# Fewer filler products on TensorE, and eight early loads that read slices of one DRAM tensor

**Profiler page.** How to read it: one execution, slowest core, us unless ns; L and a number is a source line. 1 busy time by engine, 2 the same in 40 slices (tenths; PEclk the granted TensorE clock), 3 DMA queues, 4 the chain that set the end, 5 groups by cost and what they waited for, 6 DMA issues and landing times.

```text
span 237.9 us, 5851 instructions; the slowest of 8 cores (236.4 to 237.9 us)
## 1 busy us (share of the span) xinstructions
PE 208.1 (87%) x2088; PEld 136.3 (57%) x2088; DVE 143.5 (60%) x635; ACT 148.9 (63%) x530; POOL 20.5 (9%) x61
## 2 busy tenths in 40 slices
PE   7988998889998888899999897988889989987881
PEld 3545565446674566565765564545569656545541
DVE  0076775677886788676757766847630577357332
ACT  2138977148969577688777841558449759419740
POOL 8000011100111011000000123110200000010011
PEclk9999999999999999999999999999999999999998
DMA  6999999960000000000000000000000000000000
GB/s 104 268 312 276 331 325 331 342 229 4 0 3 1 3 1 3 0 3 0 4 4 0 0 4 0 1 3 1 3 0 3 0 0 3 1 3 0 4 0 21
DMA packets 3490, 15.40 MB, mean 65 GB/s; under 512 B 512, under 2 KB 2176, under 8 KB 2560
## 3 DMA queue, kind: packets, MB, share of 16 engines
q1 hardware_dynamic: 3456, 14.97, 20.7%
HBM read 14.90 MB, written 0.07 MB: 63 GB/s over the span
## 4 chain that ended last, share of the span: by engine, by line
PE 38%; ACT 29%; DVE 17%; issue 9%; POOL 4%; DMA 1%; POOLq 0%; SPq 0%; DVEq 0%; ACTq 0%
ACT probs L1151 20%; PE scores L872 7%; PE turned L891 6%; ACT probs_t L1163 6%; PE mixed L911 6%; PE chain_ps L933 4%; PE turned L823 3%; DVE probs L1250 3%; PE scores L933 3%; POOL rstd L813 3%; PE scores L1052 2%; DVE stats L1274 2%; PE turned L1054 2%; DVE X L1301 2%; PE scores L857 2%
## 5 line engine op out<-in xcount | busy, mean ns | idle before, releaser
L1151 ACT ACTIVATE probs<-probs,minus_max 128x256 f32<-128x256 f32 (+1 forms) x176 | 85.3, 488 | 28.1 <-DVE minus_max L1250 28.0
L891 PE MATMUL turned<-ident_in,probs 128*128 128x128 f32 x336 | 47.1, 278 | 2.9 <-ACT probs L1151 2.4
L891 PEld LDWEIGHTS turned<-ident_in,probs 128*128 128x128 f32 x336 | 36.4, 141 | 12.3 <-issue 8.4
L823 PE MATMUL turned<-filler 128*128 128x384 bf16 x183 | 39.5, 343 | 1.4 <-POOL filler L786 1.2
L1163 ACT ACTIVATE probs_t<-turned 128x512 f32<-128x512 f32 (+1 forms) x63 | 33.2, 557 | 6.8 <-PE turned L891 6.8
L1151 ACT ACTIVATION_READ_ACCUMULATOR probs<-probs,minus_max 128x1 f32 x176 | 33.2, 189 | 0.0
L1250 DVE CUSTOM_DVE_ANT_0 probs<-scores,bias 128x256 f32<-128x256 f32 x64 | 23.2, 420 | 9.5 <-PE scores L872 9.5
L823 PEld LDWEIGHTS turned<-filler 128*128 128x128 bf16 x183 | 18.0, 103 | 13.1 <-issue 5.0
L1261 DVE COPY probs_t<-turned 128x512 f32<-128x512 f32 (+1 forms) x25 | 16.9, 677 | 9.4 <-PE turned L891 9.3
L809 POOL TENSOR_TENSOR variance<-moments,eps 128x1 f32<-128x1 f32 x21 | 4.1, 194 | 211.9 <-DVE moments L1276 211.9
L823 PE MATMUL mixed<-filler 128*128 128x384 bf16 x98 | 21.4, 326 | 0.0
(11 more groups left out here) (221 smaller groups left out, 293.8 us busy)
## 6 DMA issues: line engine op xcount, KB each, us to landing
bias<-in_bias SPq DMA_DIRECT2D x4, 2048.0 KB, 29.0
w_l<-in_w_l SPq DMA_DIRECT2D x2, 1024.0 KB, 14.7
rows<-in_rows SPq DMA_DIRECT2D x1, 1728.0 KB, 16.3
rows<-in_rows SPq DMA_DIRECT2D x1, 448.0 KB, 6.6
w_l<-in_w_l SPq DMA_DIRECT2D x1, 384.0 KB, 15.6
w_l<-in_w_l SPq DMA_DIRECT2D x1, 320.0 KB, 5.1
w_l<-in_w_l SPq DMA_DIRECT2D x1, 192.0 KB, 5.0
w<-in_w SPq DMA_DIRECT2D x1, 192.0 KB, 17.2
```

The costliest lines, as they stand in the source:

```text
L823: pe.matmul(warm_bank[bank], filler[:, 0:P], filler[:, :], start=bank != MIXED_BANK, stop=True, skip_group_check=True)
L891: last = pe.transpose(turned[:, half, q * S + c * P:q * S + (c + 1) * P], probs[gi % 2][:, 2 * half + q, c * P:(c + 1) * P], ident[:, :])
L1151: last = act.activation(out, out, ACT.Exp, bias=minus_max_of(a, s, m, slice(pos, pos + 1)), scale=-1.0, accum_out=sums[s][:, head(a, m, po ...
```

**Starting point.**

| | before |
|---|---|
| time, median of 3 runs | 239.59 us |
| profiled execution | 239.67 us, span of its slowest core 237.9 us |
| spans of the eight cores | 236.4 to 237.9 us |
| mean granted TensorE clock of the cores | 0.993 to 1.000 |
| TensorE busy | 208.1 us (87%), 2088 products, 301 of them fillers of `keep_warm` |
| VectorE, ScalarE, GpSimd busy | 143.5, 148.9, 20.5 us |
| bytes read over the span | 14.9 MB, nearly all in the first 53 us |

**Task.**

```python
def layer(x, ctx):                      # four variants, L0 to L3
    x = layernorm(x + self_attention(x))        # L0, L1, L3: 16 heads of 8
    x = layernorm(x + cross_attention(x, ctx))  # L0, L1, L3: 16 heads; L2: 8 heads of 16
    return layernorm(x + mlp(x))                # L0, L1, L3
# L1 adds a 16 x 256 x 256 bias to the scores of both attentions (two inputs of 4 MB a core).
# L2 ends in a recurrence over the 256 tokens:
def step(s, u_t):
    s = silu(s @ A.T) + u_t
    return s, s
```

**Change tried.** The filler digits of phase 1 sum to 110 where they summed to 230, those of phase 3 to 39 where they summed to 63. The first digits go from `d0i1017` (13, 0, 18, 1, 0, 1, 7) to `0060004` (0, 0, 6, 0, 0, 0, 4). The eight first loads have the order and the sizes they had, but read column slices of one tensor `early` of 128 x 2218 f32, in place of seven tensors.

```diff
 FILLERS1 = (
-    "d0i1017051100000001000000005100000200000900020000000242010781000000040001000202000000003000072400000"
-    "2000000000000110003000004051000000010000000120000000060000004100000006003000020101915000281913000140"
-    "050000037100008")
+    "0060004051200000001000000004000000000000300000000000242000350000000000000000101000000000000051400000"
+    "0000000000000000000000001020000000000000000000000000000000001000000003001000010100715000040712000010"
+    "010000016101008")
 FILLERS3 = (
-    "00000020007103000200050000209140610000300300002a101")
+    "001010300140000000000000000062403000002001000008201")
...
-            load("x", tok["X"][:, :, :], t["x"])
-            load("ident", ident_in[:, :], t["ident"])
-            load("l0", w_sb["l0"][:, 0:3 * P], t["w_l0"][:, 0:3 * P])
-            load("consts", causal[:, :], t["causal"])
-            load("consts", iota, t["iota"])
-            load("context", tok["C"][:, :, :], t["ctx"])
-            load("l0_rest", w_sb["l0"][:, 3 * P:], t["w_l0"][:, 3 * P:])
-            load("cols", cols[:, :], t["cols"])
+            at = 0
+            for name, dst in (("x", tok["X"][:, :, :].rearrange("p t f -> p (t f)")), ("ident", ident_in[:, :]),
+                              ("l0", w_sb["l0"][:, 0:3 * P]), ("consts", causal[:, :]), ("consts", iota),
+                              ("context", tok["C"][:, :, :].rearrange("p t f -> p (t f)")), ("l0_rest", w_sb["l0"][:, 3 * P:]),
+                              ("cols", cols[:, :])):
+                n = dst.shape[1]
+                load(name, dst, t["early"][:, at:at + n])
+                at += n
```

More of the change, by code:

```diff
@@ L1617, in _host_arrays @@
     shared["causal"] = np.where(k[None, :] > P + p[:, None], np.float32(MASKED), np.float32(0))
+    ident, w_l0, causal, iota, at_columns = (shared.pop(n) for n in ("ident", "w_l0", "causal", "iota", "cols"))
     shared = {n: c(v) for n, v in shared.items()}
@@ L1622, in _host_arrays @@
         b, part = divmod(core, TILES)
+        flat = [tokens(i[n][b]).reshape(P, -1) for n in ("x", "ctx_1024")]
         out.append(shared | {
-            "x": tokens(i["x"][b]), "ctx": tokens(i["ctx_1024"][b]),
+            "early": np.concatenate([flat[0], ident, w_l0[:, 0:3 * P], causal, iota, flat[1], w_l0[:, 3 * P:], at_columns], 1),
             "probs": tokens(i["ctxb_2048x64"][b]).reshape(P, -1),
```

**Estimate beforehand.** Bound by one chain alternating between ScalarE, TensorE and VectorE, at the very start by TensorE's fillers; 239.6 - 3.7 - 0.9 = 235.0 us, taken as 235.3 for head start lost in waits, range 232.9 to 238.2 in 8 cases of 10.

**Outcome.** The edit saved 1.5% of the run time.

| | before | after |
|---|---|---|
| time, median | 239.47 us (4 runs, 239.21 to 239.87) | 235.72 us (4 runs, 235.67 to 236.13) |
| ratio | | 0.9846, 95% interval 0.9827 to 0.9864 |
| profiled execution, its slowest core's span | 239.67, 237.9 us | 235.72, 233.9 us |
| spans of the eight cores | 236.4 to 237.9 us | 233.2 to 233.9 us |
| mean granted TensorE clock | 0.993 to 1.000 | 0.993 to 0.999 |

What follows compares the result with a forecast made beforehand.

Steps and rivals of the forecast that it cites:

- the front moves by 3.7 us: Start of the kernel: without 13 fillers before the first turn and twelve of 18 after, the front gains about 3.7 us.
- two slow turns and six slow fillers: Start, ahead of the first projection: turns about 0.8 us, fillers up to 0.34 us each, ending at about 7.4 us.
- their 3.4 and 2.9 us in the chain: Start: shares of the chain, about 8.1 us for all fillers, that belong to the two filler groups there.
- the weights of the first projection don't hold it up: First projection: its weights land at 6.6 us, before the six fillers end at about 7.4 us, so no wait.
- the thinner fillers later bring 0.9 us: Behind the start: half of the scattered fillers go, 1.8 us of the chain, counted as a gain of 0.9 us.
- one DRAM tensor is worth nothing here: First loads: one shared tensor gains nothing by itself, as no load ends last after 4.5 us.
- TensorE's clock could make the kernel slower instead: Sparse stretch: TensorE loses full clock; 20 us at half clock cost 7.6 us, about 243 us; slower overall had 0.12.
- the prediction's price: Sparse stretch: 20 us at half the clock would cost 7.6 us, with TensorE at 38% of the chain.

**Why the prediction was right, and where some of its steps missed.**

The prediction was 235.3 us and the time is 235.72 us. The main cause of the gain is that two runs of filler products no longer stand ahead of the first real ones. With only those two counts changed, 13 to 0 and 18 to 6, and everything else as before, the kernel took 235.54 us, and with the full change 235.72 us. That the number came so close is partly luck: on the slowest core the gain at the start was counted 0.5 us too small, and a gain of 0.9 us was added that did not come.

**That the fillers at the start hold everything back, and that the front moves by 3.7 us: the right cause, and on the slowest core too small.** It was reckoned as the end of the 18 fillers (11.15 us) less the end of two slow turns and six slow fillers (7.4 us). That core gained 4.2 us: the first scores, which need everything that the start prepares, began at 15.11 us before and at 10.88 us after. In the chain of waits its turns began at 4.38 us instead of 4.6 us, took 0.42 us for both instead of 0.8 us, and the six fillers ended at 6.72 us. The mean of the eight cores moved by the 3.7 us (14.21 to 10.52 us), but it is a single execution on each side, and such means differ by 0.4 to 0.6 us between kernels with the same two counts: 14.21, 14.47 and 14.62 us with 13 and 18 fillers, 10.12, 10.52 and 10.69 us with none and six.

The cores also differ from one another, as the moment at which TensorE's products halve their duration and the landing of the identity differ. The same 13 fillers ran from 4.17 to 6.38 us on one core before and from 4.58 to 7.84 us on another, the start of the first turn. After the change the turn began between 4.17 and 4.82 us. The cores were 0.7 us apart after the change and 1.5 us before, but that is not shown to come from the fillers, as with only the two counts changed they were again 1.5 us apart (9.38 to 10.83 us). That the two groups aren't worth their 3.4 and 2.9 us in the chain was in the sum too: what stood behind the 13 now runs at the slow rate itself. With the 13 put back the kernel took 237.84 us, so they were worth 2.1 us.

**That the weights of the first projection don't hold it up: so in the full change, not in every run.** In the profiled execution after the change no core waits for them. With only the two counts changed, two cores waited 0.80 and 0.22 us. With every later filler left out, one waited 0.38 us. The slack can be small: on the slowest core the weights landed at 6.6 us before, and without the 25 fillers its projection began at 6.7 us.

**That the thinner fillers later bring 0.9 us: wrong.** This is the term of the sum that failed. It took the 1.8 us that fillers have in the chain of waits behind the start, and halved it as their number is halved. The time from the first scores to the end of the span was 222.8 us before and 223.0 us after, on every core within 0.2 us or so; with the old later fillers kept it was 222.8 us, and with the new ones and the old start 223.0 us. So the thinning of the later fillers gained nothing and cost 0.2 us, by one place where the new string has two fillers and the old one had one, just ahead of a projection (0.33 us in the chain against 0.16 us). The fillers that went were for the most part not those in the chain: behind the start, the chain of the slowest core has ten fillers with 2.05 us before and twelve with 1.96 us after. Where a filler did leave the chain, something else that ended at the same time took its place. The chain of before near the end (start, duration):

```profile
225.74 0.63 PE mixed L911 x12
226.37 0.43 PE turned L823 x2
226.84 0.50 PE chain_ps L933 x2
```

And after:

```profile
221.75 0.66 PE mixed L911 x12
222.49 0.30 DVE ZT L1444
222.84 0.50 PE chain_ps L933 x2
```

From the product with the values to the projection it takes 1.10 us with the two fillers in the chain and 1.09 us without them, as a step of VectorE (line 1444) ran at the same time.

**That one DRAM tensor is worth nothing here: right with the old start, open with the new one.** With the loads alone the kernel took 239.66 us, ratio 1.0001 (0.9990 to 1.0011). With the new fillers and separate tensors it took 236.22 us, 0.5 us above the full change, of which the intervals (0.9839 to 0.9872, and 0.9827 to 0.9864) settle nothing. On the slowest core of that run the first projection waited 0.42 us for its weights. The landing of these weights varied more over the cores from their own tensor (2.6 to 5.6 us) than from the shared one (3.4 to 4.7 us).

**That TensorE's clock could make the kernel slower instead: the right mechanism, and it did not come.** The change stays clear of it: the granted clock is 1.00 in every stretch before the last one. But the fillers that it keeps carry this. With every later filler left out, and the rest as after, the kernel took 255.53 us, 19.8 us more, at a mean granted clock of 0.842 on the slowest core. That kernel is not the one for which the prediction had 7.6 us, and it lost its clock for longer than the 20 us assumed there. An estimate: if the clock is either 1.00 or 0.50, a mean of 0.842 is (1 - 0.842) / 0.5 x 253.7 = 80 us of the span at half the clock. By the prediction's price 20 us of work become 27.6 us, so 80 us would cost 80 x 7.6 / 27.6 = 22 us, near the measured 19.8. So the price fits, and what the prediction had no number for is how long the clock stays down. On the slowest core the clock fell to 0.50 after a stretch of 3 us in which TensorE did 1.41 us of work, and stayed at 1.00 in the kernel where four fillers more brought this to 2.21 us. So the 149 fillers that are left are not overhead. Of the 144 taken away, the 25 of the start were paid in time, and the other 119 together were not: most had run in idle time of the engine. The Trainium skill, "TensorE: Matmul & The Clock Gate", section "Part 1: The HAM clock gate", has it that "the default state is throttled, and activity releases the throttle"; the durations before the change agree, with 0.34 us for a filler at 1.3 us and 0.17 us for the same filler at 8 us, though the granted clock is shown as 1.00 at both.

**What to carry to other kernels.**

Look for filler products that stand in program order ahead of the first real product whose inputs have landed: there they are paid in time (here 2.1 us for 13 of them), while a filler in idle time costs nothing and taking it away gains nothing. Nor does the time that later fillers have in the chain of waits tell what taking half of them away brings: the others may be the ones in the chain, and another step may end just beside them. Judge such a change by a marker that everything passes through (here the first scores): the time before it and the time behind it, on every core, tell the parts of a mixed change apart without a run. And do not read from "removing half of them cost nothing" that the other half can go: here 143 of the 149 left were worth 20 us.

**What the runs showed of the hardware.**

- TensorE's products began at twice their later duration, and the moment of the change differed from core to core of one execution, from about 3.9 us (the wide filler took 0.45 us on one core after the change, 0.63 us on the others) to some 7 us. The granted clock is shown as 1.00 in those stretches too, so only the durations tell it. The Trainium skill, "TensorE: Matmul & The Clock Gate", section "Part 1: The HAM clock gate", says that one kernel has a different number of slow products from run to run. Here it differs between the eight cores of one execution: the same 13 fillers took from 2.3 to 3.7 us.
- Eight loads from slices of one DRAM tensor moved as many bytes in as many packets as from seven tensors. What differed was the spread of one landing, that of the first weights: 3.4 to 4.7 us over the cores of five profiled executions from the one tensor, and 2.6 to 5.6 us over those of three from separate tensors. Either way a projection could wait for it (0.38 us on one core from the one tensor, up to 0.80 us from separate ones).
- One kernel, with 13 and 18 fillers at the start and the thin ones later, has 3.2 us between its time and its longest span (241.16 and 238.0 us in the profiled execution), where all others have 1.7 to 1.8 us. In its three other runs the two are 2.9 to 3.1 us apart, so it was no single disturbance. No trace read here explains it.
